# A fused layer kernel: batch 0 first through the prelude, neighbour products on VectorE, the style network between the batches, two stack loads a group

## What was changed

On every engine batch 0 goes first. VectorE takes over the two products with swapped neighbours from GpSimd. The style network moves from ahead of both projections to between them, on TensorE and on ScalarE; the subject arithmetic that feeds it moves behind batch 1's adapter moments. ScalarE issues one Gelu on a single column at the start. The stacks are read with two transfers of 128 partitions a group instead of four of 64, from one DRAM tensor with its axes in another order.

```diff
-                for stack, dram in ((q_st, q_dram), (k_st, k_dram)):
-                    source = dram[b].rearrange("r (g h c t) s -> g h r c (t s)", g=NH // HG, h=2, c=DH)
-                    for h in range(2):
-                        sp.dma_start(stack[64 * h:64 * h + 64, g, :, :].rearrange("p t s -> p (t s)"),
-                                     source[g, h]).then_inc(stack_in[g], 16)
+                heads = slice(2 * DH * g, 2 * DH * (g + 1))
+                for kind in range(2):
+                    source = qk_dram[b, kind, :, heads].rearrange("t x r s -> (x r) t s")
+                    sp.dma_start(qk_st[:, kind, g, :, :], source).then_inc(stack_in[g], 16)
...
             rotation(0)
-            swap(0)
             rotation(1)
-            swap(1)
...
+            act.wait_ge(ones_set, 1)
+            act.activation(small[:, 56:57], ones[:, 0:1], ACT.Gelu)
...
             root(0, 0)
+            root(0, 1)
+            affine(0)
+            root(1, 0)
+            split(0, 0, qk_float, part_hi)
+            split(0, 1, rest_ready, part_mid)
...
-            root(0, 1)
-            root(1, 0)
-            affine(0)
             root(1, 1)
-            split(0, 0, qk_float, part_hi)
-            split(0, 1, rest_ready, part_mid)
             affine(1)
...
+            residual(0)
+            expert(0)
+            residual(1)
+            keep_busy(3, bank[7])
+            adapter_up(0)
+            expert(1)
+            keep_busy(4, bank[7])
+            adapter_up(1)
+            keep_busy(8, bank[7])
             pe.wait_ge(in_late, 32)
             pe.wait_ge(silu_ready, 1)
...
+            keep_busy(12, bank[7])
+            project(0)
...
             for i, (m, w, x) in enumerate(steps):
-                keep_busy(2, bank[1])
                 pe.wait_ge(hyp_in, i + 1)
-                pe.matmul(bank[6][0:m, 2 * i:2 * i + 2], w, x, start=True, stop=True).then_inc(hyp_mm, 1)
+                pe.matmul(bank[1][0:m, 2 * i:2 * i + 2], w, x, start=True, stop=True).then_inc(hyp_mm, 1)
+                keep_busy(3, bank[4])
...
+            keep_busy(10, bank[4])
+            project(1)
...
-                link(dve.tensor_tensor(xn[:, half(b), :], zn[:, half(b), :],
-                                       rot_a[:, b:b + 1, :].to_broadcast([P, QT, D]), ALU.mult))
+                dve.tensor_tensor(xn[:, half(b), :], zn[:, half(b), :],
+                                  rot_a[:, b:b + 1, :].to_broadcast([P, QT, D]), ALU.mult)
+                for e in range(2):
+                    last = dve.tensor_tensor(o[:, :, :, e], z[:, :, :, 1 - e], w[:, :, :, e], ALU.mult)
+                link(last)
...
-                dve.wait_ge(swap_done, b + 1)
...
+            weigh_experts(0)
+            add_experts(0)
+            select(0)
+            weigh_experts(1)
             expert_out(0)
+            add_experts(1)
+            select(1)
             adapter_out(0)
             expert_out(1)
...
             normalise(0, 0)
             rotate(0)
...
+            normalise(0, 1)
             adapter_out(1)
+            subject()
+            q_and_k(0)
+            split(0, 0, part_hi, rest_ready)
+            split(0, 1, part_mid, part_lo)
             normalise(1, 0)
             rotate(1)
-            q_and_k(0)
             normalise(1, 1)
-            split(0, 0, part_hi, rest_ready)
-            split(0, 1, part_mid, part_lo)
             values_of(0)
+            q_and_k(1)
+            split(1, 0, part_hi, rest_ready)
+            split(1, 1, part_mid, part_lo)
+            values_of(1)
             dve.wait_ge(hyp_in, 6)
...
```

More of the change, by code:

```diff
@@ L112, in build @@
         gate_dram = nc.dram_tensor("gate_rows", (NE, S), F32).ap()
-        q_dram = nc.dram_tensor("q_parts", (B, PRODUCTS, D, S), BF16).ap()
-        k_dram = nc.dram_tensor("k_parts", (B, PRODUCTS, D, S), BF16).ap()
+        qk_dram = nc.dram_tensor("qk_parts", (B, 2, 2, D // 2, PRODUCTS, S), BF16).ap()
         early = sb("early", [P, width(EARLY)])
@@ L226, in build @@
         (ids_ready, trig_ready, sin_done, silu_exp_done, silu_ready, ada_done, ada_ready, sel_ready, down_done,
-         gelu_ready, expert_done, expert_ready, up_done, ones_ready, rot_ready, swap_done) = (
+         gelu_ready, expert_done, expert_ready, up_done, ones_ready, rot_ready) = (
             sem(n) for n in ("ids_ready", "trig_ready", "sin_done", "silu_exp_done", "silu_ready", "ada_done",
                              "ada_ready", "sel_ready", "down_done", "gelu_ready", "expert_done", "expert_ready",
-                             "up_done", "ones_ready", "rot_ready", "swap_done"))
+                             "up_done", "ones_ready", "rot_ready"))
         var_ready, rstd_ready, norm_ready = sems("var_ready"), sems("rstd_ready"), sems("norm_ready")
@@ L371, in write_parts @@
                 for level, arrived in enumerate((part_hi, part_mid, part_lo)):
-                    for kind, dram in enumerate((q_dram, k_dram)):
+                    for kind in range(2):
                         sp.wait_ge(arrived, 2 * b + kind + 1)
@@ L376, in write_parts @@
                                    else range(level, PRODUCTS, PARTS))
-                        dest = dram[b, rows_of.start:rows_of.stop:rows_of.step]
+                        dest = qk_dram[b, kind].rearrange("t x r s -> (t x) r s")
                         source = parts[b][:, kind, level:level + 1, :].to_broadcast([P, len(rows_of), S])
-                        sp.dma_start(dest.rearrange("r d s -> d r s"), source).then_inc(stacks_out[b], 16)
+                        sp.dma_start(dest[:, rows_of.start:rows_of.stop:rows_of.step, :], source
+                                     ).then_inc(stacks_out[b], 16)
             def load_stack(group):
                 b, g = group // (NH // HG), group % (NH // HG)
-                for stack, dram in ((q_st, q_dram), (k_st, k_dram)):
-                    source = dram[b].rearrange("r (g h c t) s -> g h r c (t s)", g=NH // HG, h=2, c=DH)
-                    for h in range(2):
-                        sp.dma_start(stack[64 * h:64 * h + 64, g, :, :].rearrange("p t s -> p (t s)"),
-                                     source[g, h]).then_inc(stack_in[g], 16)
+                heads = slice(2 * DH * g, 2 * DH * (g + 1))
+                for kind in range(2):
+                    source = qk_dram[b, kind, :, heads].rearrange("t x r s -> (x r) t s")
+                    sp.dma_start(qk_st[:, kind, g, :, :], source).then_inc(stack_in[g], 16)
             for u in range(RING):
@@ L615, in _ @@
             act.wait_ge(sin_done, 1)
-            act.activation(silu_e, trig[:, 0:2], ACT.Exp, scale=-1.0).then_inc(silu_exp_done, 1)
             def root(b, n):
@@ L621, in root, with affine, split @@
                 act.activation(rstd[:, half(b)], rstd[:, half(b)], ACT.Sqrt).then_inc(rstd_ready[b], 1)
-            root(0, 0)
+            def affine(b):
+                act.wait_ge(turned[b], 1)
+                act.wait_ge(ada_ready, 1)
+                act.activation(xt[:, tokens(b)], bank[(0, 4)[b]][:, :], ACT.Identity, bias=ada[:, 2 + b:3 + b],
+                               scale=ada[:, b:b + 1]).then_inc(affine_done[b], 1)
+            def split(b, level, arrived, done):
+                for kind in range(2):
+                    act.wait_ge(arrived, 2 * b + kind + 1)
+                    act.activation(parts[b][:, kind, level, :], qk_f[b][:, 2 * kind + level, :], ACT.Copy
+                                   ).then_inc(done, 1)
+            act.activation(silu_e, trig[:, 0:2], ACT.Exp, scale=-1.0).then_inc(silu_exp_done, 1)
+            root(0, 0)
+            root(0, 1)
[3 more added lines that the diff above has]
+            split(0, 1, rest_ready, part_mid)
             act.wait_ge(in_late, 32)
-            ps = bank[6]
+            ps = bank[1]
             act.wait_ge(hyp_mm, 1)
@@ L637, in _ @@
             act.activation(bet, ps[:, 10:12], ACT.Identity, bias=L["sty_b2"][:, 1:2]).then_inc(hyp_in, 1)
-            def affine(b):
-                act.wait_ge(turned[b], 1)
-                act.wait_ge(ada_ready, 1)
-                act.activation(xt[:, tokens(b)], bank[(0, 4)[b]][:, :], ACT.Identity, bias=ada[:, 2 + b:3 + b],
-                               scale=ada[:, b:b + 1]).then_inc(affine_done[b], 1)
-            def split(b, level, arrived, done):
-                for kind in range(2):
-                    act.wait_ge(arrived, 2 * b + kind + 1)
-                    act.activation(parts[b][:, kind, level, :], qk_f[b][:, 2 * kind + level, :], ACT.Copy
-                                   ).then_inc(done, 1)
-            root(0, 1)
-            root(1, 0)
-            affine(0)
             root(1, 1)
-            split(0, 0, qk_float, part_hi)
-            split(0, 1, rest_ready, part_mid)
             affine(1)
@@ L867, in _, with residual @@
                 pe.matmul(bank[b][0:A, :], C["down"], xt[:, tokens(b)], start=True, stop=True).then_inc(down_done, 1)
-            for b in range(B):
```

(87 more changed lines are left out.)

## What the kernel has to compute

```python
# stage 0: adapter with a chosen expert, then a layer norm
hidden = gelu(x @ down_W.T + down_b)
hidden = hidden @ expert_W[idx].T + expert_b[idx] + domain_emb[idx]
x = ln(hidden @ up_W.T + up_b + x) * gamma + beta
# stage 1: rotation of channel pairs (x0,x1) by theta, (x2,x3) by phi
# stage 2: attention, 16 heads of 8 channels, with bias and mask, and a feed-forward
scale, shift = split(silu(sin_emb(timestep)) @ W_ada + b_ada)
x1 = ln(x) * (1 + scale) + shift
q, k, v = x1 @ Wq + bq, x1 @ Wk + bk, x1 @ Wv + bv
scores = where(mask, -inf, q @ k.T / sqrt(8) + attention_bias)
x = x1 + softmax(scores) @ v @ Wo + bo
x = x + gelu2(ln(x) * g2 + beta2, W1, b1) @ W2 + b2
# stage 3: style from the subject id, then a routed top-2 mixture of 8 experts
sty = relu((relu(se @ hyp_w1 + hyp_b1) @ hyp_w2 + hyp_b2) @ sty_w1 + sty_b1) @ sty_w2 + sty_b2
```

## The kernel as it stood

| what | value |
|---|---|
| median of 3 runs | 329.36 us (327.49 to 330.89) |
| the profiled execution's own time | 331.68 us |
| its span in the profile | 329.8 us |
| mean granted TensorE clock | 0.922 of full |
| TensorE busy | 284.7 us, 86% |
| VectorE busy | 244.2 us, 74% |
| ScalarE busy | 197.9 us, 60% |
| GpSimd busy | 161.0 us, 49% |
| VectorE busy from 20 to 30 us, 30 to 40 us, 40 to 49 us | 8.85, 8.92, 5.56 us |
| granted clock in the same stretches | 0.50, 0.84, 0.85 |
| first score matmul of the attention | at 49.28 us |

### Its profile

One profiled execution on the slowest core, in us unless ns is written; L12 is line 12 of the kernel. 1 busy time (PEld: TensorE's weight loads), 2 busy tenths in 40 slices (PEclk: granted clock), 3 DMA queues, 4 the chain that ended last, 5 costly groups with the idle time before them and its releaser, 6 DMA issues.

```text
span 329.8 us, 5387 instructions
## 1 busy us (share of the span) xinstructions
PE 284.7 (86%) x1784; PEld 194.0 (59%) x1784; DVE 244.2 (74%) x686; ACT 197.9 (60%) x396; POOL 161.0 (49%) x231
## 2 busy tenths in 40 slices
PE   4898586989999999879995979759998698999994
PEld 1465363555455556654462545257868697888873
DVE  3788869999989966876968988001567555899993
ACT  0711486999899988739926856700572573543551
POOL 4776006676667664636435545753364333582000
PEclk9955897899999999997999998965999979999999
DMA  5994648899998989862534643159101005611001
GB/s 199 351 386 175 205 153 299 272 377 282 338 284 323 281 289 301 292 229 85 197 129 142 230 141 127 51 158 381 46 0 33 1 2 164 187 35 44 13 0 34
DMA packets 36696, 59.65 MB, mean 181 GB/s; under 512 B 2219, under 2 KB 14484, under 8 KB 36668
## 3 DMA queue, kind: packets, MB, share of 16 engines
q1 hardware_dynamic: 34812, 54.47, 49.4%
q0 software_dynamic: 1520, 4.73, 4.1%
q10 hardware_dynamic: 336, 0.09, 0.1%
HBM read 52.06 MB, written 7.23 MB: 180 GB/s over the span
## 4 chain that ended last, share of the span: by engine, by line
PE 47%; DVE 33%; issue 6%; ACT 6%; POOL 4%; DMA 1%; another core or an unknown queue 1%; ACTq 0%; DVEq 0%; POOLq 0%
PE bank L952 13%; DVE ring L1362 7%; PE bank L963 6%; DVE hid L1587 6%; DVE hid L1595 5%; PE bank L942 4%; PE bank L980 3%; PE bank L1112 3%; PE bank L1099 3%; DVE bank L1353 3%; PE bank L1003 2%; DVE zn L1264 2%; POOL w_rest L566 2%; DVE stats L1249 2%; PE bank L859 2%
## 5 line engine op out<-in xcount | busy, mean ns | idle before, releaser
L533 POOL TENSOR_SCALAR ring<-ring,row_max 128x512 f32<-128x512 f32 x128 | 88.2, 700 | 71.8 <-DVE row_max L1362 71.7
L1362 DVE CUSTOM_DVE_ANT_0 ring<-bank,ring 128x512 f32<-128x512 f32 x128 | 82.8, 686 | 13.0 <-PE bank L942 12.4
L952 PE MATMUL bank<-early,ring 128*128 128x128 f32 x512 | 75.2, 289 | 9.7 <-ACT probs L687 8.7
L687 ACT ACTIVATE probs<-bank 128x512 f32<-128x512 f32 x128 | 71.4, 596 | 15.7 <-PE bank L952 15.4
L952 PEld LDWEIGHTS bank<-early,ring 128*128 128x128 f32 x512 | 57.1, 146 | 29.5 <-POOL ring L533 15.0
L675 ACT ACTIVATE bank<-mask 128x512 f32<-128x512 uint8 x85 | 51.3, 605 | 18.6 <-DVE row_max L1362 17.7
L963 PE MATMUL bank<-probs,v_st 128*32 128x512 f32 x256 | 33.4, 608 | 0.8 <-ACT ctx_t L696 0.8
L795 ACT ACTIVATE hid<-hid 128x512 fp32r<-128x512 f32 x32 | 20.1, 633 | 20.0 <-DVE hid L1587 19.4
L1353 DVE TENSOR_SCALAR bank<-mask 128x512 f32<-128x512 uint8 x43 | 29.7, 690 | 1.5 <-PE bank L932 1.5
L566 POOL TENSOR_TENSOR w_rest<-w_own,w_hi 128x512 fp32r<-128x512 f32 x16 | 20.4, 1298 | 18.7 <-PE bank L1112 10.3
L942 PE MATMUL bank<-qk_st 64*128 64x512 bf16 x128 | 26.0, 398 | 2.7 <-DVE bank L1353 2.6
(11 more groups left out here) (243 smaller groups left out, 498.3 us busy)
## 6 DMA issues: line engine op xcount, KB each, us to landing
ring<-in_bias SPq DMA_DIRECT2D x32, 1024.0 KB, 7.1
w_own<-in_experts SPq DMA_DIRECT2D x8, 512.0 KB, 3.8
qk_st<-q_parts SPq DMA_DIRECT2D x16, 128.0 KB
qk_st<-k_parts SPq DMA_DIRECT2D x16, 128.0 KB
qk_st<-gate_rows SPq DMA_DIRECT2D x8, 256.0 KB, 5.2
q_parts<-probs SPq DMA_DIRECT2D x4, 384.0 KB, 3.3
k_parts<-probs SPq DMA_DIRECT2D x4, 384.0 KB, 4.1
late<-in_late SPq DMA_DIRECT2D x1, 1020.0 KB, 7.3
```

The costliest lines, as they stand in the source:

```text
L533: pool.tensor_scalar(ring[:, slot, j, :], ring[:, slot, j, :], -1.0, row_max[:, n:n + 1], ALU.mult, ALU.add).then_inc(shift_done, 1)
L687: act.activation(probs[:, group % 2, j, :, qt * P:(qt + 1) * P], turned_ps[j % 2][:, :].rearrange("p (k q) -> p k q", k=QT), ACT.Exp, scal ...
L952: last = pe.transpose(turned_ps[j % 2][:, k * P:(k + 1) * P], ring[:, unit % RING, j, k * P:(k + 1) * P], ident)
L1362: dve.tensor_tensor_reduce(ring[:, slot, j, :], score_ps[j][:, :], ring[:, slot, j, :], 1.0, -3.0e38, ALU.add, ALU.max, row_max[:, n:n + 1 ...
```

## Timing with the edit

The edit cost 1.5% of the run time.

The changed kernel takes 335.09 us (median of 10 runs, 333.64 to 338.8), the kernel before in the same session 331.03 us (10 runs, 327.49 to 334.1). The ratio is 1.0146, interval 1.0098 to 1.0193, so about 4.8 us more (331.03 x 0.0146), interval 3.2 to 6.4. Ratios here leave disturbed executions out and so need not equal the quotient of two medians. The forecast was 333.0 us with a range of 328.5 to 337.0, against the 329.4 us then known for the kernel before.

What follows compares the result with a forecast made beforehand. It took batch 1's second normalisation, with VectorE loaded, to gate attention: -1.0 - 0.7 + 2.7 + 2.6 + 0.6 = +4.2 us on 329.4, about 333.3 us; it named 333.0, between 328.5 and 337.0.

Steps and rivals of the forecast that it cites:

- products on VectorE: Rotation of each batch: no wait for GpSimd's two products and a shorter addition, against two half-size products; net -1.0 us for both.
- earlier start, less the moved subject arithmetic: Expert weights: batch 0 first starts the rest about 1.4 us sooner, 0.7 us returns with the subject arithmetic; -0.7 us.
- split of batch 0 ahead of batch 1: VectorE's split of batch 0, 2.68 us, moves from behind batch 1's normalisation to ahead of it; +2.7 us.
- VectorE idle for the projection: VectorE has only batch 1's moments and the subject to fill turn, affine and projection; idles some 2.6 us.
- root of batch 1 uncovered: ScalarE's root for batch 1, once hidden behind VectorE's work on q and k, is open; +0.6 us.
- The prediction's way to the other side: Added fillers hold TensorE's full clock; batch 1 normalised some 3 us sooner, then 326 us; faster by over 1%: 0.13.
- the stacks would land sooner and be of no use: Before attention: batch 0's stacks land some 5 us sooner, but the first score waits for the priming instead.
- the new loads are neutral: Stack loads: the new shape, two transfers a group, is read many units ahead and moves nothing.
- attention could not make up a late start: Attention: VectorE-bound, it cannot make up the 4.2 us by which the first score is late.

## Review

### Why the prediction was right, and what its sum had wrong

**The main cause of the measured outcome is the new order: VectorE finishes batch 0's q, k and split before it normalises batch 1, and the style network lies between the batches, while the attention still starts only behind batch 1's projection.** Batch 1's second normalisation ended at 42.72 us instead of 36.34 and the first score matmul came at 55.29 instead of 49.28. With both orders put back and everything else of the change kept, the first score came at 49.1 and 51.9 us in two executions. The ratio to the kernel before was 1.0101 (1.0002 to 1.02) in a small set of runs and 1.0039 (0.9977 to 1.0101) in a larger one, against 1.0146 for the whole change. Either order alone is enough: with only VectorE's put back the first score came at 56.40 us and the ratio was 1.0173, with only the style network put back at 56.91 us and 1.0289.

The forecast of 333.0 us lies under the measured 335.09, inside its range, and on the right side. It expected batch 1's second normalisation, and with it the first score, 4.2 us later, from the five terms below; its own sum, 329.4 and 4.2, is 333.6, and the lower 333.0 that it named has no term behind it. The measured delay of that normalisation is 6.4 us:

| term | forecast, us | measured, us | from |
|---|---|---|---|
| products on VectorE | -1.0 | -1.13 | rotations of 2.96 and 2.81 us for 3.47 and 3.43 |
| earlier start, less the moved subject arithmetic | -0.7 | +0.90 | adapter moments 14.73 for 14.66; subject 0.83 |
| a VectorE step held by GpSimd's memset | none | +0.81 | 1.11 us for 0.30 |
| split of batch 0 ahead of batch 1 | +2.7 | +2.77 | 32.48 to 35.25 |
| VectorE idle for the projection | +2.6 | +2.79 | 2.00 + 0.79 |
| root of batch 1 uncovered | +0.6 | +0.27 | 41.12 to 41.39 |
| sum | +4.2 | +6.41 | 36.34 to 42.72 is 6.38 |

The first step that failed is the earlier start, forecast as 1.4 us gained and 0.7 returned. Putting batch 0's expert selection first let batch 0's adapter moments start at 14.73 us, against 14.66 before: nothing. TensorE, not VectorE, set the start. Its eight instructions of batch 0's residual took 2.08 us, where all sixteen of both batches had taken 2.05 us, so the expert product came at 10.80 us for 10.93. TensorE's rows, before first, then after:

```profile
8.95 2.05 PE L873 MATMUL bank<-early,xt 128*128 128x128 f32 x16
10.93 1.04 PE L880 MATMUL bank<-probs 32*32 32x512 f32 x2
```

```profile
8.79 2.08 PE L861 MATMUL bank<-early,xt 128*128 128x128 f32 x8
10.80 1.08 PE L868 MATMUL bank<-probs 32*32 32x512 f32 x2
```

VectorE waited 1.84 us for it, and then had batch 1's expert selection to finish before batch 0's moments. In the two executions with both orders put back the same eight took 1.09 and 1.96 us, VectorE's first step behind the expert product started at 10.70 and 11.77 us, and batch 0's moments at 14.11 and 15.38 us. So there was a gain of 0.55 us in one execution and a loss of 0.72 in the other; the 1.4 us came in neither. The subject arithmetic, 0.83 us, is then a plain loss in its new place, ahead of the idle wait.

The second is a cost that the prediction did not have. With the products gone from GpSimd, its two memsets ran from 22.45 to 24.41 us instead of from 31.43 to 33.37, beside the moments for batch 0's second normalisation. VectorE's last step of these moments, which had taken 0.30 us, took 1.11 and ended with the memset (its rows stand at the end of this document). It lies on the way to batch 0's projection, and so to batch 1.

The other terms held: the split of batch 0, the idle time for the projection, and the root with half its size. For the two projections the prediction named 3.51 us, which is batch 1's row; batch 0's, which VectorE now waits for, took 3.67 before.

The prediction's way to the other side, with 326 us, was that the added fillers would hold TensorE's full clock and shorten the projections. It did not happen. Batch 0's projection took 3.62 us (before 3.67), batch 1's 3.78 (before 3.51). The granted clock, last but two of the columns, read 0.50 of full in the kernel after from 20 to 30 us, which is 1.2 GHz throughout, and 0.62 from 40 to 49 us, most of it at 1.2 and the rest at 2.4 GHz:

```profile
20.00:30.00 10.00, 6.54 (x25) 4.01 (x24) 7.74 (x33) 1.07 (x3) 4.26 (x7) 0.50 0.87 319
...
40.00:49.00 9.00, 5.36 (x14) 2.88 (x15) 4.31 (x19) 1.61 (x3) 0.00 (x0) 0.62 0.38 117
```

TensorE had been idle 2.59 us before it turned batch 0 and 4.23 us before batch 1. Ahead of batch 0 the clock was at 1.2 GHz already from 18 us on, through the twelve fillers that end at 23.49 us, so they did not raise it.

That the stacks would land sooner and be of no use was right: their loads were issued at 39.75 us instead of 42.86, and the first score waited for the priming, whose end at 54.3 us is 6.0 later. That the new loads are neutral was right: alone they left the first score at 49.41 us for 49.28.

That attention could not make up a late start was right in this profile: from the first score to the last context copy it took 168.8 us, before 168.1. Yet the first score came 6.0 us later and the profiled span grew only by 3.9. The rest came back behind the attention, in TensorE's pace. Turning the context took 7.05 us before and 5.99 after, and two groups of expert products, 1.72 and 1.62 us before, took 0.89 and 0.89. The chains of waits, before first, then after:

```profile
218.07 7.05 PE bank L980 x32
...
264.82 1.72 PE bank L1112 x8
266.54 1.62 PE bank L1099 x8
```

```profile
224.75 5.99 PE bank L983 x32
...
270.29 0.89 PE bank L1115 x8
271.18 0.89 PE bank L1102 x8
```

The first is 1.06 us, the others 1.56 us together, 2.6 of the 2.8 us that came back. In six profiled executions of the kernels with parts of the change the context turn took 7.04 us each time, with first scores from 48.45 to 56.91 us, so nothing ties its 5.99 us to the change; the granted clock read 0.60 of full in that stretch, and 0.50 before. The two groups of expert products took 0.89 us each in three of those six, and one or both took longer in the other three. Over the timed runs the loss is 4.8 us, with an interval that reaches 6.4; whether the tail gives something back on average was not tried. That the time came nearer to the forecast than the 6.4 us in the prelude would have brought it is therefore in part luck.

What is open: the kernel with both orders put back may still be up to 1% slower than the one before, by the interval of the larger set, and that ratio does not contain five of its twelve times, 337.1 to 337.8 us. Why they spread from 331.3 to 337.8 us no row shows. Its chain shows the added TensorE fillers (1.82 us for eight) ahead of the style network; taking them out was not tried. Nor were the expert selection batch by batch and the early Gelu run alone; they are in every kernel with an order put back.

### What to carry to other kernels

If a stage starts only when the last of several batches is ready, finishing the first batch early gains nothing unless the gate of that stage moves too: look in the chain of waits at what releases the stage, and let the loaded engine serve the last batch's path first. Work of the other batch is the filling for an engine's waits; an order that serves one batch to its end opens those waits again, here 2.8 us. A network that seems free between two stages can be free only because another engine is late: with VectorE on time again, batch 1 waited from 35.25 to 43.68 us for it, for the split ahead of it and for the fillers behind it. So putting back one of two reorderings need not help at all, as the ratios 1.0173 and 1.0289 show against 1.0146 with both in place. And work taken off an engine moves what stands behind it to an earlier time: ask what it will then run beside.

### What the runs showed of the hardware

TensorE's pace near 9 us differs between executions of one kernel. With both orders put back, the eight residual instructions of batch 0 took 1.09 us in one execution and 1.96 us in another, although the granted clock read 1.00 of full in both from 9 to 11 us. The row of the clock and the durations disagree there; the durations decide. The Trainium skill says, in TensorE: Matmul & The Clock Gate, section What's actually happening, that the point where the clock rises varies from run to run of one kernel. By the durations the two executions agree with that.

A GpSimd memset held VectorE's small steps. In the kernel after, a step of four elements a partition took 1.11 us for batch 0 where it took 0.17 us for batch 1, and ended as the memset ended (timeline, 22 to 25 us):

```profile
22.45 0.96 POOL L513 MEMSET v_st<- 128x1024 f32 x1
22.90 0.38 DVE L1261 BATCH_NORM_AGGREGATE moments<-stats 128x2 f32<-128x6 f32 x4
23.32 1.11 DVE L1263 TENSOR_SCALAR rstd<-moments 128x4 f32<-128x4 f32 x1
23.34 1.07 POOL L514 MEMSET v_all<- 128x1152 f32 x1
```

The aggregation beside the memset ahead of it kept its 0.38 us. Before, both memsets ran from 31.43 to 33.37 us, and the same step took 0.30 us for batch 0 and 0.17 for batch 1. The Trainium skill states, in SBUF — State Buffer, section SBUF: two separate sides, that VectorE and GpSimd share a port pair, that some forms of VectorE's operations need it, and that one engine then blocks wholly until the other's instruction is done. This row agrees, 24.43 us against 24.41, and so does the addition that took 1.22 us beside GpSimd's products and 0.69 us without them.
